# Wdd in seven transfers of 2 to 8 MB, and the early down calls together

### What is the reference?

```python
B, L, D = x.shape                      # 16, 512, 512; BN = 128, h_lang is 16 x 128
dWd = ((h_lang @ Wdd.T + bdd) * 0.1).reshape(B, BN, D)   # Wdd: 65536 x 128, 33.5 MB
dWu = ((h_lang @ Wdu.T + bdu) * 0.1).reshape(B, D, BN)   # Wdu: 65536 x 128, 33.5 MB
Wd_b = Wd + dWd
Wu_b = Wu + dWu
down = relu(einsum('bld,bnd->bln', x, Wd_b) + bd)
up = einsum('bln,bdn->bld', down, Wu_b) + bu
return x + up                          # x and the result: 16.8 MB each
```

### What does the change do?

Wdd is read in seven transfers: four pairs, four pairs, then 2, 2, 2, 1 and 1. A row of a transfer (what one partition gets) has 16 KB for each pair, so 64, 64, 32, 32, 32, 16 and 16 KB. Each entry of `WDD_LOADS` gives the first pair, the count, the place (a column of x's buffer, or -1 for the Wdu ring) and how many pairs must be generated before it is issued. The first two transfers fill all of x's buffer, the third four tiles of the ring. The host lays Wdd out to match. The order of the bytes of Wdd and x on SyncE's queue is kept. On TensorE the twelve down calls of the first two chunks of x stand together behind the twelfth pair. The first x of the second group is issued after 15 pairs instead of 13.

```diff
+WDD_LOADS = [(0, 4, 0, 0), (4, 4, 32768 // 2, 0), (8, 2, -1, 0), (10, 2, 32768 // 2, 6), (12, 2, 3 * 32768 // 4, 8),
+             (14, 1, 32768 // 2, 11), (15, 1, 32768 // 2 + 4096, 12)]
+WDD_AT = {p + k: (n, at + 4096 * k if at >= 0 else -1 - k) for n, (p, count, at, _) in enumerate(WDD_LOADS)
+          for k in range(count)}
...
-            for p in range(PAIRS):
-                if p >= SLOTS:
-
-                    sp.wait_ge(generated, p - SLOTS + 1)
-                sp.dma_start(wdd_slot(p % SLOTS), wdd[p]).then_inc(wdd_loaded[p % SLOTS], 16)
-                if p == 11:
-                    load_x(0, 0, 2)
-                if p == 13:
-                    load_x(0, 2, 1)
+            def load_wdd(n):
+                p, count, at, free = WDD_LOADS[n]
+                if free:
+
+                    sp.wait_ge(generated, free)
+                sp.dma_start(wdd_place(at, count),
+                             wdd[2 * p * P * TILE:2 * (p + count) * P * TILE].rearrange("(p n) -> p n", p=P))\
+                    .then_inc(wdd_loaded[n], 16)
+
+            for n in range(4):
+                load_wdd(n)
+
+            sp.wait_ge(generated, 4)
+            load_x(0, 0, 2)
+            load_wdd(4)
+            load_x(0, 2, 1)
+            load_wdd(5)
+            load_wdd(6)
             load_x(0, 3, 1)
 
-            sp.wait_ge(generated, PAIRS - 3)
+            sp.wait_ge(generated, 15)
             load_x(1, 0, 2)
             load_wdu(0)
             load_wdu(1)
-            sp.wait_ge(generated, PAIRS - 2)
+            sp.wait_ge(generated, PAIRS)
             load_x(1, 2, 2)
             load_wdu(2)
             load_wdu(3)
-            sp.wait_ge(generated, PAIRS - 1)
             load_x(2, 0, 2)
             load_wdu(4)
             load_wdu(5)
-            sp.wait_ge(generated, PAIRS)
             load_x(2, 2, 2)
...
             def gen_wdd(p):
                 gen_free(p)
-                pe.wait_ge(wdd_loaded[p % SLOTS], 16 * (p // SLOTS + 1))
+                pe.wait_ge(wdd_loaded[WDD_AT[p][0]], 16)
...
             pe.wait_ge(x_loaded[0][0], 16)
-            down(0, 2, 0, 2)
+            down(0, 6, 0, 2)
             gen_wdd(12)
-            down(2, 4, 0, 2)
             gen_wdd(13)
-            down(4, 6, 0, 2)
-            gen_wdd(14)
             pe.wait_ge(weights_ready, 3 * PAIRS // 4)
             pe.wait_ge(x_loaded[0][2], 16)
             down(0, 3, 2, 1)
+            gen_wdd(14)
+            down(3, 6, 2, 1)
             gen_wdd(15)
-            down(3, 6, 2, 1)
```

More of the change, by code:

```diff
@@ L23 @@
 RING = 5
-SLOTS = 4
+WDD_LOADS = [(0, 4, 0, 0), (4, 4, 32768 // 2, 0), (8, 2, -1, 0), (10, 2, 32768 // 2, 6), (12, 2, 3 * 32768 // 4, 8),
+             (14, 1, 32768 // 2, 11), (15, 1, 32768 // 2 + 4096, 12)]
+WDD_AT = {p + k: (n, at + 4096 * k if at >= 0 else -1 - k) for n, (p, count, at, _) in enumerate(WDD_LOADS)
+          for k in range(count)}
 MAIN_BANKS = 6
@@ L61, in build @@
         small_loaded = sem("small_loaded")
-        wdd_loaded = [sem(f"wdd_loaded{n}") for n in range(SLOTS)]
+        wdd_loaded = [sem(f"wdd_loaded{n}") for n in range(len(WDD_LOADS))]
         wdu_loaded = [sem(f"wdu_loaded{n}") for n in range(RING)]
@@ L83, in x_col, with wdd_place, wdd_cols @@
             return x_at(g, c, b - FIRST[g], 1)
[L86 to L92, removed]
+        def wdd_place(at, n):
+            if at >= 0:
+                return x_sb[:, at:at + 2 * n * TILE]
+            return ring.rearrange("p s n -> p (s n)")[:, 0:2 * n * TILE]
+        def wdd_cols(p, h, j):
+            at = WDD_AT[p][1]
+            if at >= 0:
+                return x_sb[:, at + h * TILE + j * BANK:at + h * TILE + (j + 1) * BANK]
+            return ring[:, 2 * (-1 - at) + h, j * BANK:(j + 1) * BANK]
         block = ctx.enter_context(nc.Block())
@@ L151, in gen_wdd @@
                         last = nc.tensor.matmul(gen_ps[QUAD * j:QUAD * j + QUAD, h * BANK:h * BANK + BANK],
-                                                cond_t, wdd_cols(p % SLOTS, h, j), start=True, stop=True)
+                                                cond_t, wdd_cols(p, h, j), start=True, stop=True)
                 last.then_inc(generated, 1)
@@ L392 @@
     arrays = {
-        "wdd": lay(wdd.reshape(PAIRS, 2, COND, TILE).transpose(0, 2, 1, 3).reshape(PAIRS, COND, 2 * TILE)),
+        "wdd": np.concatenate([wdd[2 * p:2 * (p + n)].transpose(1, 0, 2).ravel() for p, n, _, _ in WDD_LOADS]),
         "wdu": lay(wdu.reshape(TILES, COND, TILE)),
```

### What does the profiler show before the change?

How to read it: one execution, slowest core, us unless ns; L and a number is a source line. 1 busy time by engine, 2 the same in 40 slices (tenths; PEclk the granted TensorE clock), 3 DMA queues, 4 the chain that set the end, 5 groups by cost and what they waited for, 6 DMA issues and landing times.

```text
span 244.6 us, 1861 instructions
## 1 busy us (share of the span) xinstructions
PE 189.4 (77%) x768; PEld 62.8 (26%) x768; DVE 118.3 (48%) x130; ACT 12.3 (5%) x17; POOL 0.2 (0%) x4
## 2 busy tenths in 40 slices
PE   0527455456539959969999999999858999999990
PEld 0001110111103322424343333333212333333430
DVE  0044635325430423310212133899765798989980
ACT  0000000000000002230042022000000000000000
POOL 0000000000000000000000000000000000000000
PEclk9999988656857999999999999999997999999998
DMA  7999999999999999999999999999999999999997
GB/s 254 412 444 429 429 429 429 423 426 429 426 437 429 421 429 433 425 406 447 405 429 426 417 425 419 419 424 425 423 426 429 421 427 425 418 387 422 428 419 286
DMA packets 10663, 101.84 MB, mean 416 GB/s; under 512 B 1312, under 2 KB 1312, under 8 KB 2464
## 3 DMA queue, kind: packets, MB, share of 16 engines
q1 hardware_dynamic: 7920, 83.89, 81.5%
q10 hardware_dynamic: 2736, 17.85, 17.5%
HBM read 84.95 MB, written 16.78 MB: 416 GB/s over the span
## 4 chain that ended last, share of the span: by engine, by line
PE 49%; DMA 45%; DVE 2%; issue 0%; ACTq 0%; SPq 0%
DMA x_sb<-x 22%; PE main_ps L183 18%; PE main_ps L171 17%; DMA ring<-wdu 11%; PE gen_ps L161 10%; DMA x_sb<-wdd 7%; DMA wu<-bases 6%; PE gen_ps L151 5%; DVE turned L270 2%; DVE x_sb L289 0%; DVE base L257 0%; ACTq L329 0%; SPq L115 0%
## 5 line engine op out<-in xcount | busy, mean ns | idle before, releaser
L270 DVE STREAM_TRANSPOSE turned<-gen_ps 128x1024 f32<-128x1024 f32 x32 | 40.0, 1250 | 96.6 <-PE gen_ps L161 49.2
L151 PE MATMUL gen_ps<-x_sb,small_sb 128*32 128x512 f32 x256 | 41.3, 774 | 37.2 <-DMA x_sb<-wdd 18.3
L171 PE MATMUL main_ps<-x_sb,neck 128*128 128x512 f32 x128 | 59.5, 615 | 6.3 <-DMA x_sb<-x 6.3
L183 PE MATMUL main_ps<-neck,wu 128*128 128x512 f32 x128 | 59.3, 611 | 0.0
L289 DVE SCALAR_TENSOR_TENSOR x_sb<-main_ps,small_sb,x_sb 128x512 f32<-128x512 f32 x64 | 44.5, 746 | 1.6
L161 PE MATMUL gen_ps<-ring,small_sb 128*32 128x512 f32 x256 | 31.9, 608 | 5.0 <-DMA ring<-wdu 5.0
L171 PEld LDWEIGHTS main_ps<-x_sb,neck 128*128 128x128 f32 x128 | 24.1, 195 | 42.7 <-issue 38.2
L183 PEld LDWEIGHTS main_ps<-neck,wu 128*128 128x128 f32 x128 | 23.8, 194 | 36.1 <-issue 29.4
L151 PEld LDWEIGHTS gen_ps<-x_sb,small_sb 128*32 128x32 f32 x256 | 8.5, 125 | 67.9 <-issue 34.8
L273 DVE SCALAR_TENSOR_TENSOR wu<-turned,base 128x512 f32<-128x512 f32 x16 | 16.8, 1048 | 0.5
L273 DVE SCALAR_TENSOR_TENSOR neck<-turned,base 128x512 f32<-128x512 f32 x16 | 16.7, 1041 | 0.5
## 6 DMA issues: line engine op xcount, KB each, us to landing
x_sb<-wdd SPq DMA_DIRECT2D x16, 2048.0 KB, 17.8
ring<-wdu SPq DMA_DIRECT2D x32, 1024.0 KB, 12.8
x_sb<-x SPq DMA_DIRECT2D x3, 3072.0 KB, 28.6
out<-x_sb ACTq DMA_DIRECT2D x6, 1536.0 KB, 10.7
x_sb<-x SPq DMA_DIRECT2D x2, 2048.0 KB, 28.6
x_sb<-x SPq DMA_DIRECT2D x2, 1536.0 KB, 29.4
out<-x_sb ACTq DMA_DIRECT2D x3, 1024.0 KB, 8.7
out<-x_sb ACTq DMA_DIRECT2D x4, 768.0 KB, 7.4
```

Of the source, the lines that this page charges most:

```text
L151: last = nc.tensor.matmul(gen_ps[QUAD * j:QUAD * j + QUAD, h * BANK:h * BANK + BANK], cond_t, wdd_cols(p % SLOTS, h, j), start=True, stop= ...
L171: last = nc.tensor.matmul(main_ps[b % MAIN_BANKS][:, :], neck[:, b, k * NECK:(k + 1) * NECK], x_col(k, b), start=(k == 0), stop=(k == DCH ...
L183: nc.tensor.matmul(main_ps[(BATCH + u) % MAIN_BANKS][:, :], wu[:, c % 2, b, :], neck[:, b, :], start=True, stop=True).then_inc(up_done, 1)
L270: nc.vector.transpose(turned[:, :], gen_ps[:, :]).then_inc(gen_turned, 1)
```

### What were the times without the change?

| | |
|---|---|
| time, median of 3 (lowest to highest) | 247.12 us (246.56 to 248.11) |
| the profiled execution: time, span | 246.39 us, 244.6 us |
| mean granted clock of TensorE | 0.934 |
| PE, DVE, ACT busy | 189.4, 118.3, 12.3 us |
| DMA | 101.84 MB, mean 416 GB/s |

### Faster or slower?

The kernel now needs 4.6% more time.

The changed kernel took 258.81 us, the median of 6 runs (256.99 to 262.56), beside 247.37 us for the kernel before, now also the median of 6. The ratio is 1.0455, with a 95% interval of 1.0406 to 1.0505: 4.1 to 5.1% slower. The run of 262.56 us was a slow one, and the ratio leaves it out. The profiled execution took 257.83 us, its span 256.0 us, 11.4 us more than the span before.

The account below looks back on a forecast made before the run. The prediction took DMA transfers to bound the kernel, with late bases opening a hole of 11 us in the stream. It added 10 us to 247.1 us for 257 us, range 246 to 261.

Parts of the forecast that it names:

- Transfers bound the kernel, and only a hole in their stream moves the time: Whole kernel: DMA queues move 423 to 432 GB/s nearly throughout, so only a gap or its removal changes the time.
- Turns by row, with rows uncut: Start of the DMA stream: engines alternate queues by whole row; 16 turns take 16.8 MB, so bases land at about 44 us.
- Late bases make a late sixth pair of Wdd tiles, and that a late next load: Wdd generation: VectorE begins at 44.5 us, the sixth pair comes at 62 us, only then are pairs 10 and 11 loaded.
- The sum: Whole kernel: an 11 us hole (62 + 2 - 53), then 247.1 + 10 = 257 us.
- Nothing is given back later, as TensorE's later work has slack: After the hole: the stream stays full to the end and TensorE has slack in waits for x and Wdu; minus nothing.
- The way to the other side: Early loads: 64 KB rows cut or turns not by row, bases by 24 us, 247 us; within 1% was given 0.27.

### Why was the prediction right, and where its sum slipped?

The main cause of the slowdown is that the first bases load landed at 43.5 us instead of 15.1 us behind Wdd rows of 64 KB, which left the DMA stream empty for about 11 us. With the two little loads (`small` and the bases) issued ahead of Wdd on SyncE's queue, and nothing else undone, the bases landed at 4.6 us and the kernel took 247.35 us instead of 258.81.

- **Transfers bound the kernel, and only a hole in their stream moves the time.** Right. After the hole the stream ran as before the change (423 GB/s from 120 to 180 us, beside 424), and the bytes missing at 70 us (4.72 MB, 11.0 us at 429 GB/s) are the longer span (11.4 us).
- **Turns by row, with rows uncut: a DMA engine takes one whole row from each queue in turn, however long.** Right. The forecast was bases at about 44 us, the trace shows 43.5. The packet count of SyncE's queue, 6624, fits one packet for each row, of up to 64 KB, and so do 6880 and 7776 with rows cut to at most 32 and 16 KB. These shorter rows brought the bases at 25.3 us (32 KB) and 15.5 us (16 KB) with transfers of the same size. This agrees with the Trainium skill, "DMA: Bandwidth & Descriptors", section "Queues, rings and completion order", by which each DMA engine goes round its queues with work, switching after a whole packet. The same section has a packet of typically 9 to 17 descriptors; here a turn was one row: `small` has 8 rows per engine, and they took as long as 8 rows of Wdd (22.9 us, beside 24.1 us for the whole first 8 MB in the run with the two little loads ahead of Wdd), and with rows of 32 KB they landed at about 14 us. The measurement decides.
- **Late bases make a late sixth pair of Wdd tiles, and that a late next load.** Right: forecast at 62 us, 62.44 measured, and the load of pairs 10 and 11 was issued at 62.45 us. That it is so close is in part luck: VectorE began at 43.54 us instead of the forecast 44.5, and the way to the sixth pair took 18.9 us instead of 18, since the second pair took 3.7 us on TensorE and the later ones 2.0.
- **The sum.** Here the prediction slipped. It worked out a hole of 11 us, from 53 to 64 us, and said that nothing is given back later, and then added 10. The ratio of 1.0455 on 247.37 us is 11.3 us (10.0 to 12.5 by its interval), nearer to 11. Both edges of the hole came earlier than forecast: no byte was moved from 52 to 54 us, and from 62 to 64 us the rate was 213 GB/s already.
- **Nothing is given back later, as TensorE's later work has slack.** Right for the time. TensorE's waits for Wdu were 5.0 us before and 4.9 after; those for x fell from 6.3 to 3.2 us, but the end, which the transfers set, didn't come earlier for that: the span grew by 11.4 us.
- **The way to the other side** (cut rows, about 247 us) was not taken, but it was the true alternative: with the rows of the large transfers cut to 32 KB the kernel took 247.69 us in a single run, with 16 KB 248.77 us.

The down calls, which the change moved as well, had no part: with them back between the pairs the kernel took 259.73 us. Nor is a gain from the large transfers shown once the hole is gone: the ratio to before is then 0.9965, with an interval of 0.9925 to 1.0005.

### What carries over to other kernels?

In these runs a small load on a second queue shared the DMA engines with the bulk load row by row, so what it had to wait for was its own rows per engine, and those ahead of it on its queue (here 8 and 8), times the length of the bulk load's rows. Before lengthening rows, look for what the first compute step waits for, and issue that first on the bulk queue. Where the next load is gated on compute, a late start of compute counts in full as soon as the bytes queued ahead of that gate (here 21.5 MB, gone by about 52 us) run out. In a stream that is full otherwise, add up the bytes moved by a point of time in both traces; the deficit divided by the rate is the loss.

### What did the runs show of the hardware that was not expected?

In these runs the first pairs after a long idle stretch of TensorE took nearly twice as long as later ones, and the granted clock doesn't always show it. TensorE's timeline in the run with `small` and the bases issued ahead of Wdd (start us, us, ..., idle before):

```profile
24.12 3.64 PE L168 MATMUL gen_ps<-x_sb,small_sb 128*32 128x512 f32 x16 [24.12 <-DMA x_sb<-wdd]
29.21 3.64 PE L168 MATMUL gen_ps<-x_sb,small_sb 128*32 128x512 f32 x16 [1.44 <-DVE turned L285]
34.22 1.92 PE L168 MATMUL gen_ps<-x_sb,small_sb 128*32 128x512 f32 x16 [1.37 <-DVE turned L285]
```

The granted clock was 1.00, the full 2.4 GHz, from 20 to 40 us, and yet the first two pairs took 3.64 us each and the third 1.92. In the kernel before it was the same: 3.64, 3.64 and then 1.92 us, at a granted clock of 1.00 from 0 to 30 us. From 44 to 52 us of the run with 16 KB rows the granted clock was 0.50, the level of 1.2 GHz, and the fifth and sixth pair took 3.64 us too; with 32 KB rows, where it was 0.50 from 44 to 46 us and 1.00 again from 48 us, the sixth took 1.92 us. That is most of the 2.1 us by which the sixth pair came later there (52.46 beside 50.35 us for the issue of the next load), and so of the dip in its stream (364 GB/s from 50 to 60 us). Why the clock fell in one and not as long in the other is open.
